# Products on two sums as pairs of 64-row matmuls that change places, in a two-layer graph network

### What does this kernel compute?

```python
def reference(x, adj, L0_gnn_W, L0_gnn_b, L1_gnn_W1, L1_gnn_b1, L1_gnn_W2, L1_gnn_b2):
    # x: 8192 x 128, adj: 8192 x 8192, weights 128 x 128 (L0_gnn_W: 128 x 256), all float32
    h = relu(layernorm(x))
    x = x + (h @ W_self.T + (adj @ h) @ W_neigh.T + b)        # W_self, W_neigh: the halves of L0_gnn_W
    h = relu(layernorm(x))
    g = relu(adj @ (h @ L1_gnn_W1) + L1_gnn_b1)
    g = relu(adj @ (g @ L1_gnn_W2) + L1_gnn_b2)
    return x + g
```

### Which lines change?

In SHARED blocks a product of 128 rows of the array becomes two matmuls of 64 rows: rows 0 to 63 add to one of the sums and rows 64 to 127 to the other. After the three products of both halves of 512 columns (turn 0) the row halves change sums (turn 1), so that each sum has had all 128 rows. A half-and-turn is a group of six matmuls; a new semaphore `groups_done` counts them, and a group starts only when the last but one has ended. Blocks of the other kinds keep their matmuls.

```diff
+        PRODUCTS = ((g_high, a_high), (g_high, a_rest), (g_rest, a_high))
+
+            def one_sum(u, accs):
+                for g, acc, opens in accs:
+                    for w, a in PRODUCTS:
+                        for half in range(HALVES):
+                            mm = nc.tensor.matmul(
+                                acc[:, cols(half)], w[:, g, u], a[:, u % DEPTH, cols(half)],
+                                start=opens and u == 0 and w is g_high and a is a_high,
+                                stop=False, skip_group_check=True)
+                return mm
+
+            def side_by_side(blk, u, accs):
+                left = blk.shared * 3 * SLABS + 3 * u
+                for turn in range(2):
+                    for half in range(HALVES):
+                        if turn == 1:
+                            pe.wait_ge(groups_done, left + (half + 1))
+                        elif half == 0:
+                            if not (u == 0 and is_first(blk.shared)):
+                                pe.wait_ge(groups_done, left)
+                        else:
+                            pe.wait_ge(slab_used, blk.n * SLABS + u)
+                        for w, a in PRODUCTS:
+                            for rows in range(2):
+                                g, acc, opens = accs[rows ^ turn]
+                                at = slice(rows * ROWS, (rows + 1) * ROWS)
+                                mm = nc.tensor.matmul(
+                                    acc[:, cols(half)], w[at, g, u], a[at, u % DEPTH, cols(half)],
+                                    start=opens and u == 0 and turn == 0 and w is g_high and a is a_high,
+                                    stop=False, skip_group_check=True, tile_position=(rows * ROWS, 0))
+                        if turn + half < 2:
+                            mm.then_inc(groups_done, 1)
+                return mm
+
...
                 for u in range(SLABS):
                     pe.wait_ge(rest_ready, blk.n * SLABS + (u + 1))
-                    for g, acc, opens in accs:
-                        for w, a in ((g_high, a_high), (g_high, a_rest), (g_rest, a_high)):
-                            for half in range(HALVES):
-                                mm = nc.tensor.matmul(
-                                    acc[:, cols(half)], w[:, g, u], a[:, u % DEPTH, cols(half)],
-                                    start=opens and u == 0 and (w, a) == (g_high, a_high),
-                                    stop=False, skip_group_check=True)
+                    if blk.kind == SHARED:
+                        mm = side_by_side(blk, u, accs)
+                    else:
+                        mm = one_sum(u, accs)
                     mm.then_inc(slab_used, 1)
```

More of the change, by code:

```diff
@@ L25 @@
 HALF = SLABS // 2
+ROWS = P // 2
 EPS = 1e-5
 LEAD_ONLY, SHARED, SIDE_ONLY, EXTRA = "lead", "shared", "side", "extra"
-Block = namedtuple("Block", "chunk rows j n kind g_needed extras extra_rows slab")
+Block = namedtuple("Block", "chunk rows j n kind g_needed extras extra_rows slab shared")
 LEAD = (0, 1, 0)
@@ L143, in build @@
                                                      if blk[-1] == EXTRA))
+    shared_before = [0]
+    for _, _, runs in chunks:
+        shared_before.append(shared_before[-1] + sum(count for count, blocks in runs for blk in blocks
+                                                     if blk[-1] == SHARED))
     final = len(chunks) - 1
@@ L217, in build @@
         slab_used = sem("slab_used")
+        groups_done = sem("groups_done")
         half_loaded = [sem(f"half_loaded{q}") for q in range(2)]
@@ L247, in build, with is_first @@
         block = ctx.enter_context(nc.Block())
+        PRODUCTS = ((g_high, a_high), (g_high, a_rest), (g_rest, a_high))
+        def is_first(number):
+            return isinstance(number, int) and number == 0
         def cols(half):
@@ L290, in run_chunk @@
             sweep, _, runs = chunks[c]
-            n, extras = starts[c], extras_before[c]
+            n, extras, shared = starts[c], extras_before[c], shared_before[c]
             extra_rows = None
@@ L299, in run_chunk @@
                         one_block(Block(c, rows, j + dj * t, n, kind, g_count(sweep, j, kind) + abs(dj) * t,
-                                        extras, extra_rows, (n - starts[c]) * SLABS))
-                        n, extras = n + 1, extras + (kind == EXTRA)
+                                        extras, extra_rows, (n - starts[c]) * SLABS, shared))
+                        n, extras, shared = n + 1, extras + (kind == EXTRA), shared + (kind == SHARED)
                         extra_rows = rows if kind == EXTRA else None
@@ L306, in run_chunk @@
                 per_turn = sum(blk[-1] == EXTRA for blk in blocks)
+                shared_per_turn = sum(blk[-1] == SHARED for blk in blocks)
                 with eng.Fori(0, count - t) as k:
@@ L314, in run_chunk @@
                                         k + (needed + t) if dj else needed,
-                                        k + extras if per_turn else extras, extra_rows, None))
+                                        k + extras if per_turn else extras, extra_rows, None,
+                                        k + shared if shared_per_turn else shared))
                         extras += kind == EXTRA
+                        shared += kind == SHARED
                         extra_rows = rows if kind == EXTRA else None
@@ L319, in run_chunk @@
                 extras += (count - t - 1) * per_turn
+                shared += (count - t - 1) * shared_per_turn
         @block.sync
```

### What did one profiled run look like?

One profiled execution on the slowest core, in us unless ns is written; L12 is line 12 of the kernel. 1 busy time (PEld: TensorE's weight loads), 2 busy tenths in 40 slices (PEclk: granted clock), 3 DMA queues, 4 the chain that ended last, 5 costly groups with the idle time before them and its releaser, 6 DMA issues.

```text
span 2207.7 us, 27659 instructions
## 1 busy us (share of the span) xinstructions
PE 2172.8 (98%) x9792; PEld 1790.8 (81%) x9792; DVE 1665.9 (75%) x1750; ACT 1419.1 (64%) x1559; POOL 18.4 (1%) x40
## 2 busy tenths in 40 slices
PE   7999999999999999999999999999999999999999
PEld 5777888888888888888788888888888888888887
DVE  7888878787676665775886868686777768677698
ACT  8977767676565564564765656565565656556575
POOL 0000000000000000000000000000000000000000
PEclk9999999999999999999999999999999999999999
DMA  8887888776666565665876767676777767778795
GB/s 333 301 303 297 318 305 312 266 290 254 265 261 240 204 250 196 228 261 202 295 287 239 289 242 289 240 294 235 273 269 262 267 236 293 264 289 304 288 354 205
DMA packets 84256, 596.10 MB, mean 270 GB/s; under 512 B 9360, under 2 KB 9360, under 8 KB 13520
## 3 DMA queue, kind: packets, MB, share of 16 engines
q1 hardware_dynamic: 79488, 575.70, 70.3%
q0 software_dynamic: 4688, 19.34, 2.4%
HBM read 586.61 MB, written 8.39 MB: 270 GB/s over the span
## 4 chain that ended last, share of the span: by engine, by line
PE 87%; DVE 6%; ACT 4%; issue 2%; DMA 1%; SPq 0%; DVEq 0%; ACTq 0%
PE lead_acc L800 45%; PE side_acc L800 26%; PE work_ps L800 13%; DVE a_rest L581 3%; ACT a_high L429 2%; PE work_ps L752 2%; ACT h_all L391 1%; DVE g_rest L585 1%; DMA a_ring<-in_adj_t 1%; DVE stats L525 1%; DVE x_buf L574 0%; DVE mean_var L534 0%; ACT h_all L410 0%; PE side_acc L752 0%; ACT g_high L435 0%
## 5 line engine op out<-in xcount | busy, mean ns | idle before, releaser
L581 DVE TENSOR_TENSOR a_rest<-a_ring,a_high 128x1024 fp32r<-128x1024 f32 x1096 | 1316.3, 1221 | 516.8 <-ACT a_high L429 505.9
L429 ACT ACTIVATE a_high<-a_ring 128x1024 fp32r<-128x1024 f32 x1096 | 1150.6, 1057 | 717.1 <-PE side_acc L800 599.6
L800 PE MATMUL lead_acc<-a_high,g_high 128*128 128x512 f32 x1744 | 546.7, 395 | 27.0 <-DVE g_rest L585 20.5
L800 PE MATMUL lead_acc<-a_rest,g_high 128*128 128x512 f32 x1744 | 538.5, 390 | 0.0
L800 PE MATMUL lead_acc<-a_high,g_rest 128*128 128x512 f32 x1744 | 538.1, 390 | 0.0
L800 PEld LDWEIGHTS lead_acc<-a_high,g_high 128*128 128x128 f32 x1744 | 321.6, 188 | 107.6 <-issue 21.3
L800 PEld LDWEIGHTS lead_acc<-a_rest,g_high 128*128 128x128 f32 x1744 | 327.9, 188 | 69.1
L800 PEld LDWEIGHTS lead_acc<-a_high,g_rest 128*128 128x128 f32 x1744 | 327.9, 188 | 69.0
L800 PE MATMUL side_acc<-a_high,g_high 128*128 128x512 f32 x896 | 276.8, 390 | 2.7 <-DVE a_rest L581 1.7
L800 PE MATMUL side_acc<-a_rest,g_high 128*128 128x512 f32 x896 | 276.0, 389 | 0.0
L800 PE MATMUL side_acc<-a_high,g_rest 128*128 128x512 f32 x896 | 275.9, 389 | 0.0
(11 more groups left out here) (50 smaller groups left out, 443.1 us busy)
## 6 DMA issues: line engine op xcount, KB each, us to landing
a_ring<-in_adj_t SPq DMA_DIRECT2D x548, 1024.0 KB, 4.9
x_rows<-x_buf POOLq DMA_DIRECT2D x8, 512.0 KB, 5.3
h_all<-in_adj_t POOLq DMA_DIRECT2D x4, 1024.0 KB, 5.8
part<-in_x_rows POOLq DMA_DIRECT2D x7, 512.0 KB, 6.4
out_rows<-o_buf POOLq DMA_DIRECT2D x7, 512.0 KB, 4.5
h_all<-x_rows POOLq DMA_DIRECT2D x6, 512.0 KB, 3.6
part<-in_x_rows SPq DMA_DIRECT2D x2, 256.0 KB, 3.1
out_rows<-o_buf SPq DMA_DIRECT2D x2, 256.0 KB, 2.0
```

Of the source, the lines that this page charges most:

```text
L429: nc.scalar.activation(a_high[:, u % DEPTH], slab_of(blk, u), ACT.Copy).then_inc(high_ready, 1)
L581: rest = nc.vector.tensor_tensor(a_rest[:, u % DEPTH], slab_of(blk, u), a_high[:, u % DEPTH].bitcast(F32), ALU.subtract)
L800: mm = nc.tensor.matmul(acc[:, cols(half)], w[:, g, u], a[:, u % DEPTH, cols(half)], start=opens and u == 0 and (w, a) == (g_high, a_high) ...
```

### How long did it take before?

| | before |
|---|---|
| median of 3 runs | 2209.52 us |
| the profiled execution, its own time | 2209.47 us |
| its span in the profile | 2207.7 us |
| PE (matmul) busy | 2172.8 us, 98%, 9792 instructions |
| PEld (weight load) busy | 1790.8 us, 81%, 9792 instructions |
| DVE (VectorE) busy | 1665.9 us, 75% |
| ACT (ScalarE) busy | 1419.1 us, 64% |
| chain that ended last | PE 87%, DVE 6%, ACT 4%, issue 2%, DMA 1% |
| read from HBM | 586.61 MB, 270 GB/s over the span |

### Faster or slower?

Slower: a run takes 1.0% more time than it did.

The changed kernel takes 2231.69 us, the median of 4 runs (2230.94 to 2232.42), against 2209.51 us before (4 runs too): 22.2 us slower, ratio 1.010 with a 95% interval of 1.0085 to 1.0115.

The account below looks back on a forecast made before the run. TensorE was taken to set the time. To 2209.5 us came 37 us, 20 for changes between block forms and 17 for added waits, with arithmetic unchanged: about 2245 us, range 2150 to 2450.

Parts of the forecast that it names:

- A pair was taken at the 227 ns: Two-sum blocks: two 64-row matmuls stream at the same time and take one whole-array matmul's turn, 227 ns, nothing gained or lost.
- Two weight loads per pair: TensorE weight loads in two-sum blocks: following each other every 112 ns, at most 224 ns, just inside 227.
- The drain at changes of form: Between whole-array and half-array blocks: about 100 changes, each may drain the array, estimated 0.2 us each, 20 us.
- The four waits per slab: TensorE, two-sum blocks: four where there was one, for groups ended 0.68 us earlier; 0.04 us per slab, 17 us.
- The way to a faster end: Two-sum blocks: halves change weights independently, the 13 ns gap vanishes, saving 69 us, leaving 2178 us; faster side 0.33.
- Issue at some 56 ns an instruction: TensorE's doubled instructions: this pace or partial collisions give 2300 to 2450 us; slower side as a whole 0.58.

### Why was the prediction right, and where its sum was off?

The prediction was a slower kernel, at 2245 us, by changes of form and by added waits. The main cause of the measured 22.2 us is the first of these: TensorE loses time whenever it goes from matmuls of the whole array to pairs of 64 rows or back, 52 times each way, at 0.247 us into pairs and 0.226 us out of them. With no such change the kernel took 2209.38 us (whole-array matmuls, all the added waits kept) and with one each way 2209.85 us (pairs nearly everywhere, with all the waits), neither to be told from the 2209.6 us before (ratios 1.0001 and 1.0002, both with an interval of 0.9992 to 1.0011); with 31 each way it took 2222.5 us, with 52 it took 2231.7 us, and with 216 it took 2312.0 us.

| changes each way | kernel | time, us | above before, us per in and out |
|---|---|---|---|
| 0 | whole-array matmuls with the added waits | 2209.38 | none (-0.2 in all) |
| 1 | pairs nearly everywhere | 2209.85 | within the noise (0.3 in all) |
| 31 | the one-sum blocks that go to `work_ps` as pairs too | 2222.54 | 0.418 |
| 52 | the change | 2231.69 | 0.427 |
| 216 | forms in turn, slab by slab | 2311.98 (one run) | 0.474 |

The kernels with 1 and 31 changes add half of the products of the blocks that they change twice and leave out the other half; they stream as many columns as before. The last column is a net value: in the changed kernel ten of the 52 entries fall into waits that were there before and cost nothing, and it has the scatter of the first matmul's start in it.

Point by point:

- A pair was taken at the 227 ns of one matmul of the whole array. Right. The pairs' starts are 0 to 0.06 us apart within a pair, and a slab stayed at 2.72 us. The Trainium skill, TensorE: Matmul & The Clock Gate, Part 3 (packing small matmuls), says that matmuls in different row groups run concurrently, with starts some 4 ns apart; the trace agrees: the distances are 3 ns in the median, though up to 57 ns.
- Two weight loads per pair were feared to be close to the limit: one after the other they would take 224 of the 227 ns, by the 112 ns of a load in a burst of 128-column matmuls. The fear was unfounded, and so the pair's time was right for another reason: the loads of the two row halves start at the same time (700.19 and 700.20 us) and last 184 ns each, so that they don't take turns.
- The drain at changes of form was estimated at 100 x 0.2 = 20 us, the 0.2 from the 0.16 us by which a matmul's record outlasts its turn. Right in kind and nearly in size: 104 changes at 0.226 and 0.247 us are 24.6 us, of which the trace shows 21.4, mainly because ten of the entries fell into waits that were there before. That each came out near 0.2 us is partly luck: the gap in front of a change is only 0.09 us longer than a turn, and the rest comes from behind it, where the second start is 0.11 us late and the following ones a little, which the prediction had not named. The Trainium skill, TensorEngine Tiling (Array Packing), Key Properties, says that a change of the tiling mode, and not merely of the tile, drains the engine. The trace agrees: within the pairs the row halves alternate freely, and where TensorE has no other wait, only at a change of mode is the next weight load not taken ahead. What the array itself does in that time is not in the trace; that it empties is the reading that fits the late load (it starts with its own matmul, 0.315 us after the last start of the old form, not one turn ahead of its matmul). The 0.11 us by which the second start is late is also the distance between the first two loads, as if the load that was not taken ahead had to be done first; this too is a reading that no run tests.
- The four waits per slab that were added, for the ends of earlier groups of six matmuls, were priced at 0.04 us per slab, 17 us in all. This is the term that was mis-sized: with all these waits kept and the pairs put back to whole-array matmuls the kernel took as long as the kernel before (1.0001, 0.9992 to 1.0011), and so it did with the waits and pairs nearly everywhere (1.0002). Each waits for work that lies a whole group (0.68 us of turns) back, and the counters' instructions added no time either. The sum was therefore 2245 us (2209.5 + 37 is 2246.5), 13 us above the measured 2231.7 us; with the drains alone it would have been 2229.5 us.
- The way to a faster end was that the 13 ns by which a turn exceeds 512 columns at 2.4 GHz would vanish if the halves changed their weights independently. It did not: the halves have their own loads and starts, in 14 of the 432 slabs steadily 30 or 57 ns apart, and the turn is 227 ns there too. So that the whole array changes its weights at one moment is not what makes the turn longer than 213 ns. What does, a half's own change of weights perhaps, was not tried and stays open.
- Issue at some 56 ns an instruction was held possible as a price on the slower side. The 48 matmuls and loads of a slab take 2.69 us at that pace, inside its 2.72 us, and the slab stayed at 2.72.

The 1.6 us by which the first matmul started later in the changed kernel's profile is not part of what the changes of form cost: in the profiles of the four experiments it started at 13.07 to 14.01 us, and that did not go with their times (13.70 us with whole-array matmuls and all waits, at 2209.38 us; 13.07 us with forms in turn, at 2311.98 us).

### What carries over to other kernels?

In this kernel, with matmuls of 512 columns, splitting a full 128-row matmul into two concurrent 64-row ones was free but brought nothing, since the array was full already, and each passage between the two forms cost about 0.24 us of TensorE time wherever TensorE had no other wait: count the passages first, and either keep one form through a whole stage or leave it alone. Waits for work that lay a group of six turns (0.68 us) or more back cost nothing measurable, even four more per slab of 2.72 us. Before pricing a new wait, look at how long ago what it waits for has ended.

### What did the runs show that had not been expected?

The second start behind a change of form is late as well, 0.335 us instead of 0.227, and so a change costs more than the gap in front of it shows (0.09 us of 0.23 to 0.25). Most of the cost lies behind it. Weight loads of different row halves overlap: in the changed kernel the two of a pair start 3 ns apart in the median and at most 17 ns in 95 of 100, and last 184 ns each. And 48 matmul and load instructions per slab of 2.72 us, one every 57 ns, with five waits among them (four in the first slab of all), left the slab at its 2.72 us.
